# First feed-forward block taken one pair of experts at a time, with products in rounded parts, in a two-layer adapter kernel

**Profiler page.** The page is one execution under the profiler, slowest core; times in us unless marked ns, Lnnn a source line. Parts: engine busy times, 40 slices in busy tenths (PEclk is TensorE's granted clock), DMA queues, the critical chain, the costliest instruction groups (busy, mean ns, idle before and its releaser), DMA issues.

```text
span 1429.1 us, 31059 instructions
## 1 busy us (share of the span) xinstructions
PE 1378.6 (96%) x8757; PEld 1207.2 (84%) x8757; DVE 937.5 (66%) x2760; ACT 940.2 (66%) x2746; POOL 594.0 (42%) x680
## 2 busy tenths in 40 slices
PE   4999998999999997999999999999999999999999
PEld 3864556888888886899999999999999998888876
DVE  6426315777776760788888888888888885333344
ACT  3010115999999971898988898989888985333231
POOL 3100000333333357677777777777777740000000
PEclk8897999999999998999999999999999999999999
DMA  6700654555565449688888888888888894453301
GB/s 185 295 13 24 211 176 162 179 168 187 165 215 160 137 141 316 183 297 295 294 278 289 280 288 287 297 295 287 283 285 275 290 312 122 133 169 105 122 1 59
DMA packets 231144, 295.08 MB, mean 206 GB/s; under 512 B 29018, under 2 KB 167834, under 8 KB 231090
## 3 DMA queue, kind: packets, MB, share of 16 engines
q1 hardware_dynamic: 199890, 189.67, 40.6%
q0 software_dynamic: 31200, 104.73, 21.9%
HBM read 232.39 MB, written 61.95 MB: 206 GB/s over the span
## 4 chain that ended last, share of the span: by engine, by line
PE 89%; DVE 5%; ACT 2%; issue 2%; DMA 1%; SPq 1%; ACTq 0%; DVEq 0%
PE PS L613 74%; PE PS L610 15%; DVE R_ L1404 2%; ACT R_ L1086 1%; DMA scratch_vn<-M_ 1%; DVE A_ L1401 1%; DVE A_ L1404 1%; SPq L303 1%; DVE M_ L1407 1%; DVE A_ L1407 0%; DMA A_<-in_L_cond_log_dt 0%; ACT M_ L1086 0%; DMA scratch_knT<-M_ 0%; ACT A_ L1086 0%; DVE M_ L1404 0%
## 5 line engine op out<-in xcount | busy, mean ns | idle before, releaser
L613 PE MATMUL PS<-R_ 128*128 128x512 f32 (+4 forms) x2952 | 740.9, 394 | 19.2 <-DVE R_ L1404 10.4
L613 PEld LDWEIGHTS PS<-R_ 128*128 128x128 f32 (+3 forms) x2952 | 531.2, 190 | 113.1 <-issue 10.5
L1086 ACT ACTIVATE M_<-PS 128x512 f32<-128x512 f32 (+2 forms) x490 | 270.5, 554 | 148.5 <-PE PS L610 67.4
L610 PE MATMUL PS<-cst,M_ 128*128 128x128 f32 x1632 | 253.5, 278 | 9.6 <-DMA M_<-in_L_ffn_gate_w 2.4
L1404 DVE TENSOR_TENSOR R_<-A_,R_ 128x416 fp32r<-128x416 f32 (+2 forms) x312 | 210.4, 676 | 79.1 <-ACT R_ L1086 76.1
L565 POOL DMA_INDIRECT A_<-scratch_kT,idc x212 | 216.7, 1022 | 59.8 <-issue 55.6
L543 POOL TENSOR_TENSOR x1T<-x1T 128x512 f32<-128x512 f32 x80 | 103.2, 1289 | 330.5 <-DVE x1T L1404 330.4
L613 PE MATMUL PS<-M_ 128*128 128x128 f32 (+1 forms) x1408 | 227.2, 305 | 0.4 <-ACT M_ L1086 0.4
L1086 ACT ACTIVATE R_<-A_ 128x416 fp32r<-128x416 f32 (+2 forms) x312 | 183.6, 594 | 65.7 <-PE PS L613 60.3
L610 PEld LDWEIGHTS PS<-cst,M_ 128*128 128x128 f32 x1632 | 194.8, 143 | 21.7 <-issue 10.6
L613 PEld LDWEIGHTS PS<-M_ 128*128 128x128 f32 x1408 | 179.8, 192 | 29.1 <-issue 27.9
(11 more groups left out here) (107 smaller groups left out, 1091.0 us busy)
## 6 DMA issues: line engine op xcount, KB each, us to landing
A_<-scratch_kT SPq DMA_DIRECT2D x300, 128.0 KB
scratch_qT<-M_ SPq DMA_DIRECT2D x32, 512.0 KB, 3.0
M_<-scratch_qT SPq DMA_DIRECT2D x32, 512.0 KB
scratch_oT<-M_ SPq DMA_DIRECT2D x30, 512.0 KB
A_<-scratch_oT SPq DMA_DIRECT2D x8, 1920.0 KB, 10.6
A_<-scratch_kpad POOLq DMA_DIRECT2D x4, 2048.0 KB, 11.6
M_<-in_L_cond_k_cache SPq DMA_DIRECT2D x8, 1024.0 KB, 7.1
scratch_kT<-A_ SPq DMA_DIRECT2D x8, 1024.0 KB, 5.1
```

The costliest lines, as they stand in the source:

```text
L610: return nc.tensor.transpose(o, i, cst[0:rows, C_ID:C_ID + rows])
L613: return nc.tensor.matmul(o, l, r, start=start, stop=stop)
L1086: return nc.scalar.activation(o, i, ACT.Copy)
```

**Old kernel.**

- median of 3 (lowest to highest): 1432.46 us (1432.23 to 1434.97)
- profiled execution: time, span: 1430.98 us, 1429.1 us
- granted TensorE clock, mean: 0.98
- PE, PEld busy: 1378.6 us (96%), 1207.2 us (84%)
- DVE, ACT, POOL busy: 937.5, 940.2, 594.0 us
- moved by DMA: 295.08 MB, mean 206 GB/s
- GB/s in slices 4, 5, 6 of 40 (143 to 250 us): 211, 176, 162, with the engines 0.6, 0.5, 0.4 busy
- GB/s in slices 17 to 27: 278 to 297, with the engines 0.8 to 0.9 busy

**Task.**

```python
def _L0_ffn_ref(x, base_w, base_b, A, B, router_w):     # 16 experts, rank 64, top 2
    base_out = einsum("bsi,oi->bso", x, base_w) + base_b
    res_hidden = einsum("bsi,ri->bsr", x, A)
    probs = softmax(einsum("bsi,ei->bse", x, router_w))
    topw, topi = top_k(probs, 2)
    topw = topw / (sum(topw) + 1e-06)
    combine = sum(one_hot(topi, 16) * topw[..., None], axis=-2)
    delta = einsum("bse,bsr,eor->bso", combine, res_hidden, B)
    return base_out + delta * 0.5

x = x + _L0_ffn_ref(_L0_cond_ref(x, ...), ...)          # the kernel's x1
...                                                     # q, k, v = x1 times Wq, Wk, Wv; norm, rope,
                                                        # attention over cached keys and values, Wo, second mixture
```

**Change tried.** The routing weights are no longer spread by TensorE: ScalarE copies the turned weights out, a transfer stores them, and transfers read each row back 64 times over (4 MB in all). Each pair of each half (16 steps) is then multiplied by VectorE, rounded by ScalarE, and its remainder taken by VectorE; TensorE adds it to four open sums as three fp32r products for each of four feature blocks, with B kept as a high and a low part. Key transposes come in half slots, one behind each step from the third to the fourteenth, two banks in turn; four half slots and four base products come ahead of the first step. The low parts of x1 are made by quarters of one half, and the first projection tiles need only the first half's. Values of chunks 10 and 11 get four more staging buffers, the first mask rows of attention are made from the start of chunk 11, ahead of the second batch's key gather, and the first key split and the exponential's table come within chunk 11. Buffers move to make room.

The core of the diff, in the order of the engines' queues (sync, GpSimd, TensorE, ScalarE, VectorE):

```diff
+            sp.wait_ge(ct_cp, 1)
+            sp.dma_start(cwT, v(M_, M_CT, [1, TOK], rows=E0)).then_inc(cw_out, 16)
+            sp.wait_ge(cw_out, 16)
+            def repeat_weights(k, t, o, first, n, half):
+                for e in range(2):
+                    sp.dma_start(v(t, o + first * 512, [512, n], [1, 512], p0=R0 * e, rows=R0),
+                                 dap(cwT, (2 * first + e) * TOK + half * 512, [[0, R0], [2 * TOK, n], [1, 512]])).then_inc(cw_in[k], 16)
+
+            repeat_weights(0, M_, M_U, 0, 2, 0)
+            repeat_weights(1, M_, M_U, 2, 6, 0)
+            for half in range(2):
+                key_store(0, half)
+                key_load(1, half)
+            repeat_weights(2, A_, A_Z1, 0, 8, 1)
+            with sp.Fori(1, 3) as i:
...
-            gather_keys(1, 1, True)
-            pool.wait_ge(pj_done, NST)
+            pool.wait_ge(pj_done, NST - NT)
             mask_row(0, 0, True)
             mask_row(1, 1, True)
+            gather_keys(1, 1, True)
             for par in range(2):
...
+            def expert_product(m):
+
+                a = m % 8
+                pe.wait_ge(el_ok, m + 1)
+                for j in rows_done(m // 8):
+                    bh, bl = (rounded(o + a * 512 + j * P, P) for o in (M_BT, M_BL))
+                    o = sum_bank(m // 8, j)
+                    mm(o, bh, hidden_ring(m, 0), False, False)
+                    mm(o, bl, hidden_ring(m, 0), False, False)
+                    last = mm(o, bh, hidden_ring(m, 1), False, a == E0 // 2 - 1)
+                    if a == E0 // 2 - 1:
+                        last.then_inc(y_done, 1)
+                if a < E0 // 2 - 1:
+                    last.then_inc(ex_done, 1)
+
+            def keys_part(q):
+
+                n = 4 + q // 2
+                if q % 2 == 0:
+                    pe.wait_ge(slot_in[n % 2], (208 if n % 2 == 0 else 152) + 8 * (n - 4))
+                for j in (0, 1) if q % 2 == 0 else (2, 3):
+                    pe.wait_ge((tp_act, tp_dve)[j % 2], n * 2 + j // 2)
+                    for k in range(4):
+                        last = tp(bank(j % 2, P, k * P), raw(n % 2, k, j))
+                    last.then_inc(tp_done, 1)
...
+            pe.wait_ge(rh_cp, 2)
+            base_product(0, 1)
+            base_product(0, 2)
             pe.wait_ge(ct_cp, 1)
-            for half in range(2):
-                for a in range(E0 // 2):
-                    n = half * 8 + a
-                    if n >= 2:
-                        pe.wait_ge(z_ok, n - 1)
-                    spread_weights(n, half, a, E0)
-            for half in range(2):
-                pe.wait_ge(z_ok, half * 8 + 8)
-                for j in range(NJ):
-                    n = half * 4 + j
-                    if n == 0:
-                        pe.wait_ge(rh_cp, 2)
-                    if n >= 4:
-                        pe.wait_ge(x1_ok, n - 3)
-                    o = bank(4 + n % 4)
-                    if n not in (0, 3):
-                        base_product(half, j)
-                    for a in range(E0 // 2):
-                        last = mm(o, v(M_, M_BT + a * 512 + j * P, [1, P]),
-                                  v(A_ if half else M_, (A_Z1 if half else M_U) + a * 512, [1, 512]), False, a == E0 // 2 - 1)
-                    last.then_inc(y_done, 1)
-
-                    if n == 0:
-                        pe.wait_ge(z_ok, 16)
-                    slot_jobs(n % 2, 4 + n, (208 if n % 2 == 0 else 152) + 8 * n)
-
+            base_product(1, 0)
+            base_product(1, 1)
+            for q in range(4):
+                keys_part(q)
...
+            for m in range(E0):
+                if m == E0 // 2:
+                    for j in (2, 3):
+                        pe.wait_ge(x1_ok, j - 1)
+                        last = base_product(1, j)
+                    last.then_inc(bw_done, 1)
+                expert_product(m)
+                if 2 <= m < 14:
+                    keys_part(m + 2)
+                if m == 13:
+                    pe.wait_ge(x1_ok, 4)
+                    weight_job(0, 0, 272)
+                    weight_job(0, 1, 272)
+                if m == 14:
+                    weight_job(0, 2, 272, 1, 1)
+                    weight_job(0, 3, 272, 2, 2)
+
+            def turn_rows(t):
                 for j in range(NJ):
-                    last = tp(bank(6 + t % 2, P, j * P), v(x1T, j * TOK + t * P, [1, P]))
+                    last = tp(turned_bank(t)[:, j * P:(j + 1) * P], v(x1T, j * TOK + t * P, [1, P]))
                 last.then_inc(r_done, 1)
 
-
-
-
-            pe.wait_ge(r_cp, NT)
+            pe.wait_ge(wj_act, 4)
+            pe.wait_ge(wj_dve, 4)
             pe.wait_ge(tp_act, 24)
             pe.wait_ge(tp_dve, 24)
-            pe.wait_ge(xl_ok, 1)
+            for t in range(4):
+                turn_rows(t)
+            pe.wait_ge(x1_ok, 8)
+            for t in range(4, NT):
+                if t < 6:
+                    pe.wait_ge(r_cp, t - 3)
+                turn_rows(t)
+
+            pe.wait_ge(r_cp, 4)
+            pe.wait_ge(xl_ok, 4)
...
-            pe.wait_ge(v_cp, NST - NROT)
...
+            pe.wait_ge(v_cp, NST - NROT - 2)
+            pe.wait_ge(ql_ok, 1)
             scores(0, 0)
+            pe.wait_ge(v_cp, NST - NROT)
...
-                        stage_free(c, t)
-                        copy(wide(M_, M_ST + ((t // 2) % 2) * 1024 + (t % 2) * 512), bank(t % 4)).then_inc(v_cp, 1)
+                        k = (c - 10) * 4 + t // 2
+                        if t % 2 == 0 and k < 2:
+                            stage_free(c, t)
+                        elif t % 2 == 0 and k == 2:
+                            act.wait_ge(ab_ok, NROT)
+                        elif t % 2 == 0 and k >= 6:
+                            act.wait_ge(st_out[k % 2], 16 * (NROT // 4 + 1))
+                        copy(wide(M_, value_rows(c, t // 2) + (t % 2) * 512), bank(t % 4)).then_inc(v_cp, 1)
+                        if s == NROT + 3:
+                            nc.scalar.activation(stat[:, 49:50], cst[:, C_S:C_S + 1], ACT.Exp)
+                        if s == NST - 4:
+                            split(0, 0)
...
+            def round_expert(m):
+
+                act.wait_ge(z_ok, m + 1)
                 if m >= 2:
-                    act.wait_ge(kst_out[half], 16 * (m // 2))
-                even_jobs(4 + m, lambda j: (v(A_, A_KS[half] + j * S, [128, 16], [1, S]), v(PS, j * 512, [S, 16], [1, S])))
+                    expert_done(m - 2)
+                copy(hidden_ring(m, 0), wide(A_, A_ZT + (m % 4) * 512)).then_inc(eh_ok, 1)
...
+            def weigh_hidden(m):
+
+                k = 0 if m < 2 else 1 if m < 8 else 2
+                dve.wait_ge(cw_in[k], 32)
+                if m >= 4:
+                    dve.wait_ge(eh_ok, m - 3)
+                tt(wide(A_, A_ZT + (m % 4) * 512), token_weights(m), wide(A_, A_RH + (m // 8) * 512), ALU.mult).then_inc(z_ok, 1)
+
+            def split_expert(m):
+
+                dve.wait_ge(eh_ok, m + 1)
+                tt(hidden_ring(m, 1), wide(A_, A_ZT + (m % 4) * 512), hidden_ring(m, 0).bitcast(F32), ALU.subtract).then_inc(el_ok, 1)
+
+            def add_residual(half):
+
+                for n, j in enumerate(rows_done(half)):
+                    dve.wait_ge(y_done, half * 4 + n + 1)
+                    o = wide(x1T, j * TOK + half * 512)
+                    stt(o, sum_bank(half, j), biasc[:, j:j + 1], o, ALU.add, ALU.add).then_inc(x1_ok, 1)
+
+            def split_rows(half, j):
+
+                o = j * TOK + half * 512
+                tt(rounded(M_XL[half] + j * 512), wide(x1T, o), rounded(M_XH + o).bitcast(F32), ALU.subtract).then_inc(xl_ok, 1)
...
+            for m in range(3):
+                weigh_hidden(m)
+            split_expert(0)
+            split_expert(1)
+            for q in range(4):
+                stage_keys(q)
+            for m in range(E0 // 2):
+                weigh_hidden(m + 3)
+                split_expert(m + 2)
+                if m >= 2:
+                    stage_keys(m + 2)
+            add_residual(0)
+            tables(0, wq)
+            tables(1, wk)
...
+            for m in range(E0 // 2, E0):
+                if m + 3 < E0:
+                    weigh_hidden(m + 3)
+                if m + 2 < E0:
+                    split_expert(m + 2)
+                if m < 14:
+                    stage_keys(m + 2)
+                if m == 9:
+                    dve.wait_ge(bw_done, 1)
+                    dve.wait_ge(xh_ok, 4)
+                if 9 <= m < 13:
+                    split_rows(0, m - 9)
+                if m in (13, 14):
+                    for j in range(2):
+                        chunk_job(12, 0, (m - 13) * 2 + j, (m - 13) * 2 + j + 1)
+            add_residual(1)
             dve.wait_ge(xh_ok, 8)
             for j in range(NJ):
-                last = tt(rounded(M_XL + j * TOK, TOK), v(x1T, j * TOK, [1, TOK]), rounded(M_XH + j * TOK, TOK).bitcast(F32),
```

(144 more changed lines are left out.)

66 lines of the change are left out of this document (19 added, 47 removed).

**After the run.** Run time went down by 2.3%.

The changed kernel takes 1399.62 us (median of 4, 1398.98 to 1401.49) against 1432.66 us before: a ratio of 0.9768, 95% interval 0.9751 to 0.9785, or 33 us less. The forecast was 1390 us within 1379 to 1402.

The account below looks back on a forecast made before the run. TensorE was taken to bound the kernel from the convolution to the projections. Savings of 28 us before the projections, 2 in their first products and 11.5 at the values sum to about 42 us: 1390 us, range 1379 to 1402.

Parts of the forecast that it names:

- forecast direction: Whole kernel: faster 0.96, the same 0.01, slower 0.03.
- The values' stall: At the values: the 8.36 us stall goes, with about 2.2 us of slowed products behind it.
- the restart of attention: Before the first scores: about 1 us goes.
- The spreading of the routing weights: Ahead of the base products: TensorE's wait for the routing weights and their spreading go, 3.15 and 16.14 us.
- The seam: Last key transposes to first projection product: 15.3 us shrink to 7, turning of x1 and Wq included.
- The 2 us for the first projection products at full clock: Start of the projections: first products take 228 instead of 464 ns each, saving 2 us.
- The triples: Feed-forward steps: three fp32r products at 0.69 us replace one fp32 product at 0.87 us; 64 save 12 us.
- The new waits: Feed-forward steps: weights' round trip, rope's phases, x1's first quarter and slots of keys cost 10 us.
- The strongest case against the forecast: Key queue: serial stores and loads, 4 MB of weights ahead, expose some 50 us; near 1437 us; slower 0.03.

**Why the forecast direction and range held, and the sum did not.**

The kernel went from 1432.66 to 1399.62 us, 33 us less, and the main cause is work and waits taken off TensorE, which bounds it here. Two parts carry it. With the values of chunks 10 and 11 staged through two buffers again the kernel took 1411.07 us, so the four further buffers are worth 11.4 us. The other 22 us come from the feed-forward block and its seam with the projections, where the time from the turning of the routing weights to the first projection product fell from 125.1 to 105.9 us and the first twelve projection products from 5.04 to 3.00 us. Of the single parts of these 19.2 us only the product form and the transfers were tried alone; that the absent products that spread the routing weights over the ranks (19.3 us with the wait ahead of them) and the shorter seam carry them is read from the two traces.

Step by step:

- The values' stall. The prediction took 8.36 us of idle time, 2.2 us of slowed products behind it and about 1 us ahead of the first scores, 11.5 us in all. The trace after has no stall there, and putting the two buffers back costs 11.4 us, 9.8 of it in the trace as a stall of 7.25 us and 2.5 us of slowed products. This step held; the restart of attention alone gained 0.5 us instead of 1.
- The spreading of the routing weights. Its 19.3 us were to go entirely; in the trace after, TensorE passes from turning these weights to base products with no gap. Held. Part of what went was the clock: before, the granted clock was 0.50 all through the spreading, though TensorE was busy there (us, busy of PE, PEld, DVE, ACT, POOL, granted clock, share of the DMA engines' time, GB/s):

```profile
110.50:126.60 16.10, 16.10 (x33) 8.21 (x33) 10.36 (x15) 0.00 (x0) 0.00 (x0) 0.50 0.00 0
```

- The seam. The prediction shortened 15.3 us to 7, the turning of x1 and Wq included. The trace shows 3.4 us from the last step to the first projection product and some 1.8 us of Wq's blocks inside the last steps, 5.2 us. A little better than predicted. The 2 us for the first projection products at full clock came too (5.04 to 3.00 us for twelve).
- The triples. The prediction counted 12 us for 64 triples of fp32r products at 0.69 us in place of 64 fp32 products at 0.87 us, on the ground that whatever TensorE does there is paid in full. The prices were right (a step of four took 2.98 against 3.60 us as the timelines model it), the ground was not. With single fp32 products put back into the changed kernel it took 1399.75 us, by the median no more than with triples, by the ratio to the kernel before as measured beside it some 4 us more (0.9799 against 0.9768), and the stretch from the turning of the routing weights to that of x1 grew by 2.4 us only. With the transfer of the second half's routing weights left out (that half is then multiplied by what the buffer held, so only the time has a meaning), the same exchange cost 9.3 us (1390.68 to 1399.94). So in the kernel as changed most of what the triples save is turned into a new wait.
- The new waits. Here lies the miss: 10 us were allowed, and the trace shows about 20, so that the stretch from the turned routing weights to the first projection product took 105.0 us instead of 96. Before the first step there are 4.4 us of idle time and 2.7 us lost on key transposes behind it, at a granted clock of 0.50; 5.96 us for a load of keys, 2.9 us lost to the slower clock behind it; 1.9 us for x1's first quarter ahead of the ninth step; 2.4 us for the first load of Wq.

The range held all the same because it reached 12 us above the sum; the measured time lies 2.4 us below its upper end.

The largest of these waits has a shown cause. Stores and loads of keys and the repeated routing weights share one queue, and the 2 MB for the second half are issued ahead of the third load of keys. Up to the end of that wait the DMA engines are busy all the time, as the table by stretches of the changed kernel shows (columns as above):

```profile
122.00:132.30 10.30, 5.93 (x31) 4.75 (x30) 3.88 (x6) 2.39 (x4) 0.00 (x0) 0.72 0.30 78
132.30:155.80 23.50, 23.46 (x118) 19.37 (x116) 8.95 (x14) 5.85 (x10) 0.00 (x0) 0.98 1.00 268
155.80:161.70 5.90, 0.00 (x0) 0.00 (x0) 3.10 (x5) 0.63 (x1) 0.00 (x0) 0.91 1.04 337
161.70:168.00 6.30, 6.28 (x20) 5.33 (x21) 1.29 (x2) 0.60 (x1) 0.00 (x0) 0.54 0.76 266
```

The DMA share is 1.00 and 1.04 while TensorE first works and then stands still, and behind the wait the granted clock is 0.54. Without these 2 MB the kernel took 1390.68 us, 8.9 us less, as much as the 5.96 us of wait and the 2.9 us behind it; no wait for keys was left. That a later transfer in a queue pays for the bytes ahead of it agrees with the Trainium skill, "DMA: Bandwidth & Descriptors", section "Queues, rings and completion order", by which each DMA engine takes a ring's descriptors in order. The trace agrees: the load issued at 147.89 us released TensorE only at 161.72, 13.8 us later, where the median load of keys before took 7.1. Whether the place of the 2 MB in the queue decides, or only their bytes, is not shown: the run took away both.

Behind the wait the granted clock is, for most of the row, the lower of TensorE's two levels (1.2 instead of 2.4 GHz): eight transposes and a step took 1.97 and 4.91 us instead of 1.04 and 2.98. The Trainium skill, "TensorE: Matmul & The Clock Gate", section "What's actually happening", has the half rate as the default state, which activity releases; the trace agrees here, with 0.54 behind this 5.96 us gap and 1.00 from 168 us on, but in the kernel before the clock stayed at 0.50 through 16.1 us of busy spreading products. The prediction had counted this price at the old stalls, and counted none for the new ones: neither for this nor for the gap of 4.12 us before the first step.

The smaller wait at the start has a shown cause too. VectorE's third multiplication waited 7.39 us for a second transfer, ahead of the first splits and key copies in its own queue. With the third row of weights moved from the second transfer into the first, the first step came 5.5 us earlier, 4.1 of them the wait and 1.4 the lower clock behind it. Yet the kernel took 1399.22 us against 1399.62, a difference that can't be told from nothing, and the wait for keys grew to 7.86 us. With the 2 MB of the second half left out as well it took 1387.48 us, 3.2 us less than with these 2 MB alone left out, with intervals that overlap; the stretch from the turning of the routing weights to that of x1 was 4.2 us shorter. The two waits are in a row: what is won at the first is partly lost at the second, until the second is gone.

The strongest case against the forecast had been that transfers set the pace. It was right in kind: they cost 9 us, where the prediction put some 50 for a slower kernel.

Left open: the 1.9 us for x1's first quarter and the 2.4 us for Wq's load were seen and not tried. Nor was an arrangement tried that brings the second half's weights in at another place of the queue.

**What to carry to other kernels.**

When a stage is made faster on its main engine, divide the bytes that it must move by the new time before counting the gain: here 2 MB for each slot of keys (its load and its store) and 2 MB of repeated weights filled the queue, and a saving of 11 us on TensorE was worth 0 to 4 us until those 2 MB were out of the way, and 9 us then. When transfers that repeat a small array (64 KB read back as 4 MB) replace engine work, price what they do to the other transfers: here the half of them that ran beside the keys cost 8.9 us. To price one of two coupled changes, undo each with and without the other.

**What was not expected of the hardware.**

The repeated rows moved slowly although nothing else was moved at the time: four transfers, 2 MB in all, issued from 111.11 us, released VectorE's third multiplication at 125.21 us, 14 us later, or about 149 GB/s, where 268 to 337 GB/s were moved in the stretches with keys. Why was not tried.

The time ahead of the block differs between executions of nearly the same program: the turning of the routing weights began at 105.50 to 109.53 us in the seven profiles of changed kernels, with nothing changed ahead of it among them. Differences of 1 to 3 us between single profiles are therefore read within the block, not from the span.
